# A fused attention and feed-forward kernel on eight cores: another order of its second stage, and of its first loads and products

**Profiler page.** One profiled execution on the slowest core, in us unless ns is written; L12 is line 12 of the kernel. 1 busy time (PEld: TensorE's weight loads), 2 busy tenths in 40 slices (PEclk: granted clock), 3 DMA queues, 4 the chain that ended last, 5 costly groups with the idle time before them and its releaser, 6 DMA issues.

```text
span 285.4 us, 5512 instructions; the slowest of 8 cores (281.9 to 285.4 us)
## 1 busy us (share of the span) xinstructions
PE 266.2 (93%) x2287; PEld 147.9 (52%) x2287; DVE 211.8 (74%) x371; ACT 156.8 (55%) x204; POOL 102.0 (36%) x63
## 2 busy tenths in 40 slices
PE   4488998989999999999999999999999999999994
PEld 1476453436444654464446445644464644445782
DVE  0687877998779787878787779788979775653464
ACT  2056576628663766467655765575468699612010
POOL 4011450507150805080517052605171487107200
PEclk9999999999999999999999999999999999999999
DMA  5798543232422332242224221002740000000004
GB/s 131 242 350 312 214 141 97 76 120 77 147 76 74 91 134 74 77 134 88 75 76 153 70 90 59 0 2 74 261 147 2 0 2 0 2 0 2 0 0 147
DMA packets 8808, 27.24 MB, mean 95 GB/s; under 512 B 1488, under 2 KB 1872, under 8 KB 8656
## 3 DMA queue, kind: packets, MB, share of 16 engines
q1 hardware_dynamic: 8064, 26.30, 27.6%
q10 hardware_dynamic: 720, 0.59, 0.7%
HBM read 25.84 MB, written 1.05 MB: 94 GB/s over the span
## 4 chain that ended last, share of the span: by engine, by line
PE 71%; DVE 15%; ACT 6%; DMA 3%; issue 2%; POOL 1%; DVEq 0%; SPq 0%; ACTq 0%
PE pP L864 25%; PE pD L927 23%; PE pP L851 6%; PE pP L887 5%; DMA XN<-x_rows 3%; ACT RQ L379 2%; DVE BM L492 2%; PE pA L987 2%; ACT WQ L377 2%; PE pS L915 2%; DVE QHL L498 2%; DVE AHL L561 2%; PE pS L899 1%; PE pA L812 1%; PE pS L987 1%
## 5 line engine op out<-in xcount | busy, mean ns | idle before, releaser
L864 PE MATMUL pP<-CHL,WQ 128*128 128x512 f16 x468 | 105.0, 379 | 1.6 <-DVE WQ L498 1.0
L927 PE MATMUL pD<-AHL,WD 128*128 128x512 f16 x384 | 85.7, 379 | 1.3 <-issue 0.6
L330 POOL TENSOR_TENSOR WQ<-RQ,WQ 128x1024 f16<-128x1024 f32 (+1 forms) x27 | 56.4, 2099 | 64.0 <-ACT RQ L379 64.0
L864 PEld LDWEIGHTS pP<-CHL,WQ 128*128 128x128 f16 x468 | 44.6, 99 | 52.6 <-DVE WQ L498 1.1
L927 PEld LDWEIGHTS pD<-AHL,WD 128*128 128x128 f16 x384 | 36.9, 99 | 44.6 <-issue 2.5
L330 POOL TENSOR_TENSOR WD<-RD,WD 128x1024 f16<-128x1024 f32 x16 | 34.0, 2130 | 68.5 <-ACT RD L379 68.5
L377 ACT ACTIVATE WQ<-RQ,SC 128x1024 f16<-128x1024 f32 (+1 forms) x27 | 30.3, 1124 | 8.9 <-DVE SC L522 8.9
L492 DVE TENSOR_REDUCE BM<-RQ 128x1 f32<-128x1024 f32 (+1 forms) x29 | 34.3, 1194 | 0.3
L498 DVE SCALAR_TENSOR_TENSOR QHL<-pP,QHL 128x512 f16<-128x512 f32 x32 | 22.0, 689 | 15.0 <-ACT QHL L394 14.7
L568 DVE SCALAR_TENSOR_TENSOR X<-pD,undo,X 128x512 f32<-128x512 f32 x32 | 23.6, 737 | 10.1 <-PE pD L927 10.1
L379 ACT ACTIVATE RQ<-RQ,SC 128x1024 f32<-128x1024 f32 (+1 forms) x27 | 30.2, 1120 | 0.0
(11 more groups left out here) (124 smaller groups left out, 293.9 us busy)
## 6 DMA issues: line engine op xcount, KB each, us to landing
RQ<-w_heads SPq DMA_DIRECT2D x24, 512.0 KB, 4.4
RD<-w_dense SPq DMA_DIRECT2D x16, 512.0 KB, 3.3
X<-x_cols SPq DMA_DIRECT2D x1, 1024.0 KB, 18.5
RQ<-w_base SPq DMA_DIRECT2D x2, 512.0 KB, 6.2
RQ<-q_ffn SPq DMA_DIRECT2D x2, 512.0 KB, 4.1
out<-XN SPq DMA_DIRECT2D x3, 256.0 KB, 2.9
XN<-x_rows ACTq DMA_DIRECT2D x2, 256.0 KB, 9.2
XN<-x_rows SPq DMA_DIRECT2D x2, 256.0 KB, 9.0
```

The source lines that it names most:

```text
L330: pool.tensor_tensor(part(pair, 1), raw(pair), part(pair, 0), ALU.subtract).then_inc(s["w_lo"], 1)
L864: last = mm(pP[number(i, t) % 2][:, :], head_piece(i, t, w, c), CHL[:, h, c, :], start=(c == 0 and w + h == 0), stop=(c == NC - 1 and w == 1))
L927: last = mm(pD[c % 2][:, :], WD[i % 2][:, w, c, g * P:(g + 1) * P], AHL[:, h, g, :], start=(g == 0 and w + h == 0), stop=(g == G - 1 and w ...
```

**Old kernel.**

- median of 3 runs: 287.4 us (287.22 to 288.99)
- profiled execution, its own time: 287.13 us
- span of its slowest core (core 7): 285.4 us
- spans of the 8 cores: 281.9 to 285.4 us
- TensorE busy: 266.2 us (93%)
- VectorE busy: 211.8 us (74%)
- ScalarE busy: 156.8 us (55%)
- GpSimd busy: 102.0 us (36%)
- chain that ended last: PE 71%, DVE 15%, ACT 6%, DMA 3%

**Task.**

```python
# x: (128, 32, 512); cond, label: (128,)
W = cond_weights[cond]                       # (128, 32, 32), 16 conditions
c = einsum('bct,bcd->bdt', x, W)             # mixes the 32 tokens
q, k, v = split(c @ w_qkv.T)                 # 32 query heads, 8 key/value heads, 128 wide
p = softmax(causal(q @ k.T / sqrt(128)))
x = x + (p @ v) @ w_dense.T
t = x @ W2.T + 0.5 * (x @ lora_A[label]) @ lora_B.T
x = x + t @ (scale * (qweight - zero_point)).T + bias
```

**Change tried.** The rows of x come in two transfers of two tiles in place of four of one, and two small loads move from ScalarE's queue to SyncE's, behind X2. VectorE places the picked matrices (`bd`) before it takes the maxima of x, which it now takes two tiles at a time. TensorE runs 13 products of zeros behind the picking products, then all four mixes, then the first bound, then 8 more products of zeros. The first keys are projected in four pieces of 128 tokens in place of two of 256. In the stage of head 1 the values of head 1 are projected right behind the attention product of head 0 and its scores come next, all four query projections stand ahead of that attention, and the bound of head 2 stands behind the first dense product. The streams of ScalarE and VectorE for this stage are written out in an order that fits.

```diff
-    WARM = 5
+    WARM, WARM_LONG, WARM_KEYS = 5, 13, 8
-    x_rows = ext("x_rows", [NT, P, E])
+    x_rows = ext("x_rows", [NT // 2, P, 2, E])
 # SyncE
-            sp.dma_start(XN[:, 0, :], x_rows[0, :, :]).then_inc(x_in[0], 16)
-            sp.dma_start(XN[:, 2, :], x_rows[2, :, :]).then_inc(x_in[2], 16)
+            sp.dma_start(XN[:, 0:2, :], x_rows[0, :, :, :]).then_inc(x_in[0], 16)
...
             sp.dma_start(X2[:, :, :], x_cols).then_inc(s["xt_in"], 16)
+            sp.dma_start(fsc[:, :], ffn_affine.to_broadcast([P, 2])).then_inc(s["fsc_in"], 16)
+            sp.dma_start(label[:, :], label_rows).then_inc(s["label_in"], 16)
 # ScalarE
-            for n in (1, 3):
-                act.dma_start(XN[:, n, :], x_rows[n, :, :]).then_inc(x_in[n], 16)
-            act.dma_start(fsc[:, :], ffn_affine.to_broadcast([P, 2])).then_inc(s["fsc_in"], 16)
-            act.dma_start(label[:, :], label_rows).then_inc(s["label_in"], 16)
+            act.dma_start(XN[:, 2:4, :], x_rows[1, :, :, :]).then_inc(x_in[1], 16)
...
             probabilities_high(0)
+            split(1)
+            projected(1, QT + 2)
+            split(1)
+            projected(1, QT + 3)
+            attended(0)
+            split(1)
+            projected(1, VT)
+            exponentials(1)
+            split(3)
+            probabilities_high(1)
+            split(3)
-            for i in range(1, KV):
+            for i in range(2, KV):
 # VectorE
-            for n in range(2):
-                dve.wait_ge(x_in[n], 16)
-                absmax(xrow[:, n:n + 1], XN[:, n, :]).then_inc(s["hot_ready"], 1)
             dve.wait_ge(s["picked"], 1)
...
             absmax(wrow[:, :], picked).then_inc(s["hot_ready"], 1)
-            for n in range(2, NT):
+            dve.wait_ge(s["clear_done"], 1)
+            for n in range(NT // 2):
                 dve.wait_ge(x_in[n], 16)
-                absmax(xrow[:, n:n + 1], XN[:, n, :]).then_inc(s["hot_ready"], 1)
+                absmax(xrow[:, 2 * n:2 * n + 2], XN[:, 2 * n:2 * n + 2, :]).then_inc(s["hot_ready"], 1)
...
             scales("d0")
+            dense_undo(0)
             scores(0)
+            next_max(1)
             projected(1, QT)
             probabilities(0)
             projected(1, QT + 1)
             probabilities_low(0)
+            next_max(1)
+            projected(1, QT + 2)
+            projected(1, QT + 3)
+            attended(0)
+            next_max(1)
+            score_undo(1)
+            projected(1, VT)
+            scores(1)
+            update(0, 0)
+            scales(2)
+            score_undo(2)
+            update(0, 1)
+            probabilities(1)
+            update(0, 2)
+            probabilities_low(1)
+            next_max(1)
+            update(0, 3)
+            next_max(1)
-            for i in range(1, KV):
+            for i in range(2, KV):
 # TensorE
             last.then_inc(s["picked"], 1)
+            for n in range(WARM_LONG):
+                mm(pT[:, :], cold[:, 0:P], cold[:, 0:512], start=True, stop=True)
...
-                for n in range(2):
-                    tokens = slice(n * TOK // 2, (n + 1) * TOK // 2)
-                    pe.wait_ge(s["c_lo"], (n + 1) * NT // 2)
+                for n in range(NT):
+                    tokens = slice(n * P, (n + 1) * P)
+                    pe.wait_ge(s["c_lo"], n + 1)
...
-            mix(0)
-            mix(1)
+            for n in range(NT):
+                mix(n)
             bound("first")
-            mix(2)
-            mix(3)
+            for n in range(WARM_KEYS):
+                mm(pS[:, :], cold[:, 0:P], cold[:, 0:512], start=True, stop=True)
             first_keys()
...
                 project(i, QT)
                 if i == 1:
-                    project(i, QT + 1)
-                    project(i, QT + 2)
+                    for t in range(QT + 1, QT + G):
+                        project(i, t)
                 attend(i - 1)
+                if i == 1:
+                    values(i)
+                    scores(i)
+                    dense(i - 1, 0)
+                    bound(i + 1)
+                    for c in range(1, NC):
+                        dense(i - 1, c)
+                    continue
```

More of the change, by code:

```diff
@@ L170, in build_program @@
         s = {n: ctx.enter_context(nc.semaphore(n)) for n in names}
-        x_in = [ctx.enter_context(nc.semaphore(f"x_in{n}")) for n in range(NT)]
+        x_in = [ctx.enter_context(nc.semaphore(f"x_in{n}")) for n in range(NT // 2)]
         rq_in = [[ctx.enter_context(nc.semaphore(f"rq_in{m}{k}")) for k in range(PAIRS)] for m in range(2)]
@@ L433, in _ @@
             probabilities_high(0)
-            STEPS = {1: (1, 1, 0, 0, 1, 3, 3), KV - 1: (1, 1, 1, 1, 2, 3, 3)}
-            for i in range(1, KV):
+            split(1)
[9 more added lines that the diff above has]
+            split(3)
+            STEPS = {KV - 1: (1, 1, 1, 1, 2, 3, 3)}
+            for i in range(2, KV):
                 steps = STEPS.get(i, (1, 1, 1, 1, 1, 3, 2))
@@ L443, in _ @@
                     projected(i, QT)
-                if i == 1:
-                    split(steps[0])
-                    projected(i, QT + 2)
                 attended(i - 1)
@@ L630, in _ @@
             absmax(wrow[:, :], picked).then_inc(s["hot_ready"], 1)
-            for n in range(2, NT):
+            dve.wait_ge(s["clear_done"], 1)
+            for n in range(NT // 2):
                 dve.wait_ge(x_in[n], 16)
-                absmax(xrow[:, n:n + 1], XN[:, n, :]).then_inc(s["hot_ready"], 1)
-            dve.wait_ge(s["clear_done"], 1)
-            dve.wait_ge(s["hot_ready"], 4 + NT)
+                absmax(xrow[:, 2 * n:2 * n + 2], XN[:, 2 * n:2 * n + 2, :]).then_inc(s["hot_ready"], 1)
+            dve.wait_ge(s["hot_ready"], 4 + NT // 2)
             dve.tensor_tensor(bmax["first", "x"][:, 0:NT], xrow[:, :], wrow[:, :], ALU.mult).then_inc(s["bmax_done"], 1)
@@ L674, in _ @@
             probabilities_low(0)
-            MAXIMA = {1: (0, 1, 0, 2, 1, 1), 2: (1, 1, 1, 1, 1, 1), KV - 3: (1, 1, 1, 0, 1, 2), KV - 2: (1, 1, 1, 1, 1, 1),
+            next_max(1)
[16 more added lines that the diff above has]
+            next_max(1)
+            MAXIMA = {2: (1, 1, 1, 1, 1, 1), KV - 3: (1, 1, 1, 0, 1, 2), KV - 2: (1, 1, 1, 1, 1, 1),
                       KV - 1: (1, 0, 0, 0, 0, 0)}
@@ L703, in _ @@
                 attended(i - 1)
-                if i == 1:
-                    next_max(maxima[1])
                 if i > 1:
@@ L724, in _ @@
                     event(i + 1)
-                if i == 1:
-                    dense_undo(0)
                 next_max(maxima[3])
                 update(i - 1, 0)
-                if i == 1:
-                    score_undo(1)
                 scores(i)
@@ L806, in _ @@
             last.then_inc(s["picked"], 1)
+            for n in range(WARM_LONG):
+                mm(pT[:, :], cold[:, 0:P], cold[:, 0:512], start=True, stop=True)
             def mix(n):
                 pe.wait_ge(s["bd_ready"], n + 1)
-                pe.wait_ge(x_in[n], 16)
+                pe.wait_ge(x_in[n // 2], 16)
                 for c in range(NC):
@@ L1094 @@
         in_maps.append({**shared,
-                        "x_rows": np.ascontiguousarray(xc.reshape(NT, P, E)),
+                        "x_rows": paired(xc.reshape(NT, P, E)),
                         "x_cols": chunk_rows(turned(x[part]).reshape(BC * S, E).T),
```

**Estimate beforehand.** In the first 75 us, VectorE's serial chain and, at the very start, x's arrival were taken to hold TensorE, which carries nearly all work. 287.4 - 2.6 (second stage) - 0.3 (start) = 284.5 us, range 282.8 to 286.9.

**Outcome.** Run time went down by 1.0%.

The kernel takes 284.49 us (median of 4 runs, 284.19 to 285.29) where the kernel before took 287.46 us on the same chip (4 runs): ratio 0.9896, 95% interval 0.9872 to 0.9921. That is 1.0% faster, 3.0 us. The profiled execution took 285.29 us, with spans of 279.6 to 282.7 us on the eight cores.

What follows compares the result with a forecast made beforehand.

Steps and rivals of the forecast that it cites:

- the second stage: Stage of head 1: its new order adds no product and removes small TensorE waits, about 2.6 us in all.
- the start: Loads, mixes, first bound and first keys: an earlier bound and finer keys give 0.3 us in all.
- one of two bound waits: Stage of head 1: the maxima come earlier, so one of two TensorE waits before bound products, 0.7 us, should go.
- The 0.8 us set aside for what stays: Stage of head 1: 0.8 us kept for bank turns and the second dense buffer.
- The step on the values: Stage of head 1: the values fill TensorE's 0.6 us wait before dense, for the low half of the attention result.
- the fourth query projection: Stage of head 1: it fills TensorE's 0.9 us wait before attention, for the low probabilities.
- the second dense buffer: Stage of head 1: its update now stands behind the softmax on VectorE; shares the 0.8 us kept with bank turns.
- the arrival of x: Start: the bytes ahead of x are the same, so its landing was given no change.
- the mixes: Start: all four take 4.6 us, from about 1.5 us earlier, if zeros keep the clock up; bound some 0.2 us earlier.
- The way to 290 us: Start: a pause before x drops the clock, mixes take 7.6 us, x lands later; slower case, chance 0.06.
- the finer keys: Start: they finish earlier, but query scales still stand behind two VectorE maxima of 2.33 us, so little counts.

**Why the predicted time was right, and which of its steps were not.**

The prediction said 284.5 us, 2.6 us from the second stage and 0.3 us from the start; measured were 284.49 us. The main cause is the new order of the stage of head 1: with nothing else changed it took the kernel to a ratio of 0.9933 (1.9 us, interval 1.1 to 2.7), and the time between the first scores and the second attention product fell from 36.3 to 34.0 us on every core. The new start made alone gave 0.9967 (0.9 us, interval 0.2 to 1.7, from two runs). The stage brought less than was said and the start more, and neither time is known to better than 0.8 us; that the total is right to a hundredth is luck.

Of the second stage it was said that it adds no product, and takes away waits of TensorE between 34 and 70 us, where TensorE was idle 3.4 us. This held. The waits of 0.9 us for the probabilities and 0.6 us for the attention result's low halves went, and one of two bound waits of 0.7 and 0.5 us. The 0.8 us set aside for what stays was too little: between the first scores and the second attention TensorE still waits twice for a bank (0.6 us together), at the second bound (0.5 us) and at the third dense product, whose buffer is freed late by VectorE (0.5 us). That is 1.6 us left of 3.7 us, and the stretch is 2.3 us shorter, not 2.6.

The step on the values held, as far as it goes. They were said to fill the wait for the low halves of the attention result. With the values put back behind the dense products, and nothing else, the time between the first scores and the second attention grew by 1.6 us, TensorE waited 2.4 us for those halves, and the kernel was at 1.0006 of the time before (0.9978 to 1.0035). So without them the rest of the order brings no measurable time, though 0.85 us of that stretch. But with the fourth query moved ahead nothing else stood in that place, so any work of enough length might have done.

The step that failed is the fourth query projection. It was said to fill the 0.9 us before attention. It does fill them, but they are no gain. With that projection put back behind attention the 0.9 us return, and yet the stretch from the first scores to the second attention is 0.6 us shorter (33.24 us against 33.86). VectorE is busy 31.84 of the 36 us from 34 to 70 us and TensorE 33.87, and each waits for the other in turn. The extra projection ahead of attention holds up the attention product by 2.0 us, and VectorE stands idle 1.06 us for the fourth query; TensorE pays for that with later releases of the dense buffer and of the bound, 0.5 us each. The prediction took the idle time of TensorE as what the stage can win, and followed VectorE's stream only for the second dense buffer.

The start was predicted at 0.3 us and measured 0.9 us. How far it was mis-sized stays open: the interval holds 0.3, and the traces of all cores give about 0.5 us, 0.4 us of it before the first scores. Its parts are better known than its sum.

First, the arrival of x was given no change. For its first user it came later: the first maximum of x started at 6.9 to 7.1 us in the mean of the cores in three kernels with four transfers, and at 8.3 to 8.8 us in five kernels with two. This step failed. VectorE now waits for two tiles in one transfer before it starts. The last part of x comes at most 0.6 us later: the longest time from issue to landing was 7.0 us in the mean with four transfers and 7.6 us with two.

Second, the mixes were said to run at the rate of the second pair, 4.6 us for four, to start 1.5 us earlier, and to bring the bound 0.2 us earlier; with the 3.79 us of the first pair these terms give 0.7 us and not 0.2. The mixes took 3.8 us. The bound came no earlier in the mean (12.8 us, 12.6 before), as the first maximum of x came 1.3 us later. The zeros are needed for that: without them the first bound started at 14.7 us and the first query projection at 25.6 us in place of 22.8 us. The way to 290 us named in the prediction, a clock that falls between the zeros and x, did not come: between the end of the zeros and the first mix lay at most 1.2 us on any of the 8 cores, and all mixes ran at the full rate. In the kernel with the fourth query put back one core paused 2.8 us there, and its mixes still took 2.0 us a pair.

Third, the prediction read one core, and half of what this stretch gained lies in what the others show. From the first bound to the first query projection cores 3, 4, 6 and 7 needed 10.5 to 10.6 us before, and cores 0, 1, 2 and 5 needed 11.3 to 11.4 us. Windows of core 5 before, then of core 5 after (length, then PE, PEld, DVE, ACT, POOL busy, and behind them the granted clock):

```profile
12.00:16.00 4.00, 2.98 (x14) 2.71 (x14) 2.67 (x6) 0.92 (x2) 0.00 (x0) 0.50 1.02 322
16.00:20.00 4.00, 4.00 (x27) 3.38 (x26) 3.53 (x6) 2.91 (x5) 0.00 (x0) 0.70 1.00 359
```

```profile
12.00:16.00 4.00, 3.11 (x20) 1.77 (x18) 3.31 (x8) 1.92 (x4) 0.00 (x0) 1.00 0.99 329
16.00:20.00 4.00, 3.82 (x66) 3.68 (x67) 4.00 (x5) 2.32 (x4) 1.16 (x1) 1.00 0.99 332
```

Before, core 5 ran both its mix pairs and the beginning of its keys with the granted clock at 0.50, the 1.2 GHz level, behind an idle time of 4.4 us ahead of the first mix and one of 1.0 us ahead of its bound. Its second mix pair took 3.8 us and its keys 3.3 us, where other cores took 2.0 to 2.8 us and 2.8 us. In the changed kernel the clock is at 1.00 and the time from first bound to first query is 10.0 to 10.1 us on all 8 cores. The Trainium skill says of this, in "TensorE: Matmul & The Clock Gate", section "What's actually happening", that the low rate is the default and that activity releases it. The trace agrees in kind: the same mix product took 421 ns behind a long pause and 275 ns behind products of zeros. But adding the 13 products of zeros alone to the old start gave nothing that can be measured (0.9921 against 0.9933, first query projection at 23.5 us against 23.4). So the 13 zeros are not enough by themselves. Which part of the rest counts most (matrices placed first, no bound between the mixes, eight more zeros ahead of the keys) was not tried.

Fourth, of the finer keys it was said that they finish earlier and little of it counts, since the query scales still stand behind two maxima on VectorE that take 2.33 us together. The maxima still take 2.33 us, and TensorE still waits 1.0 us ahead of its first query; on cores that ran at full rate before, bound to query shortens by 0.4 to 0.5 us only, with the second mix pair taken out of that stretch as well. This step held.

Against these stands a loss that the prediction did not have. In every kernel with the new start VectorE takes the low half of head 0's last query 0.5 us behind ScalarE's high half, where 0.1 us passed before, and the first scores come 0.4 us later after the first query (14.1 us against 13.7 us on all cores). ScalarE's and VectorE's rows, before (core 7), then after (core 1):

```profile
37.68 0.57 ACT L394 ACTIVATE QHL<-pP 128x512 f16<-128x512 f32 x1
38.35 0.69 DVE L498 SCALAR_TENSOR_TENSOR QHL<-pP,QHL 128x512 f16<-128x512 f32 x1 [0.68 <-ACT QHL L394]
```

```profile
36.13 0.57 ACT L392 ACTIVATE QHL<-pP 128x512 f16<-128x512 f32 x1
37.22 0.69 DVE L504 SCALAR_TENSOR_TENSOR QHL<-pP,QHL 128x512 f16<-128x512 f32 x1 [1.09 <-ACT QHL L392]
```

It is there without the zeros too, and its cause stays open.

**What to carry to other kernels.**

When two engines feed each other in turn, the idle time of the fuller one is not the prize of a reordering. Follow the other engine's stream through the new order as well, and ask of each filler what it holds up: a query projection that covered a 0.9 us wait made the stretch 0.6 us longer, while the values, put where TensorE would otherwise wait for VectorE's halves, made it 1.6 us shorter. Read the start on all cores, since the clock and the arrival of a load differ between them, and the slowest core sets the time.

**What the runs showed of the hardware.**

- The larger transfers of x arrive later for their first user. Two of 512 KB let VectorE start at 8.3 to 8.8 us in the mean, four of 256 KB at 6.9 to 7.1 us, while the longest time from issue to landing differs by 0.6 us only (7.6 against 7.0 us). The spread of that start between the cores of a run is 1.4 to 4.4 us over all kernels.
- The granted clock of the profile can read 1.00 while products run at the low rate. With the new stage and the old start, core 2 shows 1.00 from 8 to 12 us, and these are its mixes (duration ns min/median/max):

```profile
8.00:12.00 4.00, 3.52 (x16) 3.48 (x16) 2.56 (x9) 0.00 (x0) 0.00 (x0) 1.00 0.51 168
```

```profile
L832 PE MATMUL pA<-bd,XN x16: 421/421/579, 8.5 to 11.8; 128*128 128x128 f32 x16
```

  The same product takes 275 ns in the changed kernel. The Trainium skill warns of such records in "TensorE: Matmul & The Clock Gate", section "Seeing it yourself", and this run agrees: the duration of one known product is the better witness.
- A core's clock at 0.50 for some 10 us at the start cost about 0.9 us between first bound and first query (11.4 against 10.5 us), although its second mix pair alone took up to 1.7 us longer (3.8 against 2.0 us).
- A pause of TensorE in the first 15 us did not always bring the low rate. Behind one of 2.1 us the keys of one core took 5.0 us with the granted clock at 0.50; behind ones of 2.6 and 2.8 us other cores went on at the full rate.
